# Expert rows of a decoder layer: the last two slots returned through an array of their own

**Profile.** One profiled execution on the slowest core, in us unless ns is written; L12 is line 12 of the kernel. 1 busy time (PEld: TensorE's weight loads), 2 busy tenths in 40 slices (PEclk: granted clock), 3 DMA queues, 4 the chain that ended last, 5 costly groups with the idle time before them and its releaser, 6 DMA issues.

```text
span 251.2 us, 5531 instructions
## 1 busy us (share of the span) xinstructions
PE 210.0 (84%) x1381; PEld 155.8 (62%) x1382; DVE 141.7 (56%) x561; ACT 116.2 (46%) x280; POOL 122.6 (49%) x153
## 2 busy tenths in 40 slices
PE   0799999697988979787986799699999999997830
PEld 0246765354544535455665589599999999976310
DVE  0338999787879787974676643334444334321340
ACT  2386267535345454515632355455555666500270
POOL 8005011515766574838655675445556665570350
PEclk9999999999999999999997799999999999999795
DMA  7999995070715344331014123212222222116641
GB/s 177 304 326 321 335 313 168 1 235 1 218 58 170 105 139 136 115 120 53 30 48 118 38 72 84 78 44 86 84 84 84 76 84 66 38 50 177 167 115 52
DMA packets 31540, 31.20 MB, mean 124 GB/s; under 512 B 3408, under 2 KB 27984, under 8 KB 31424
## 3 DMA queue, kind: packets, MB, share of 16 engines
q1 hardware_dynamic: 26224, 23.66, 32.2%
q0 software_dynamic: 2528, 5.22, 6.3%
q10 hardware_dynamic: 2768, 2.08, 3.2%
HBM read 13.13 MB, written 16.78 MB: 119 GB/s over the span
## 4 chain that ended last, share of the span: by engine, by line
PE 44%; POOL 10%; DVE 9%; issue 7%; ACT 5%; DMA 3%; POOLq 1%; ACTq 1%; DVEq 0%
PE ps L824 16%; PE ps L808 5%; PE ps L810 4%; PE ps L809 4%; POOL x_rows L511 4%; POOL rstd L484 2%; PE ps L624 2%; PE ps L873 2%; DMA y_in<-y_rows 2%; PE ps L794 2%; ACT pay L941 2%; PE ps L632 2%; PE ps L641 2%; PE ps L609 2%; ACT x L919 1%
## 5 line engine op out<-in xcount | busy, mean ns | idle before, releaser
L559 POOL DMA_INDIRECT y_rows<-prod,ridx x46 | 44.2, 960 | 34.1 <-DVE ridx L1435 25.3
L1030 ACT ACTIVATE g_sb<-ps,b_sb 128x256 f32<-128x256 f32 x92 | 36.1, 475 | 29.7 <-PE ps L810 29.7
L824 PE MATMUL ps<-w_sb,g_sb 128*128 x368 | 45.1, 276 | 0.0
L824 PEld LDWEIGHTS ps<-w_sb,g_sb 128*128 128x128 f32 x368 | 42.9, 192 | 0.6 <-issue 0.2
L511 POOL DMA_INDIRECT x_rows<-pay,rowi x32 | 34.5, 1078 | 15.1 <-issue 7.3
L1445 DVE TENSOR_TENSOR ysum<-ps,b_sb 128x256 f32<-128x256 f32 x23 | 9.8, 425 | 45.1 <-PE ps L824 45.1
L624 PE MATMUL ps<-kv,upto 128*128 128x512 f32 x64 | 32.6, 613 | 0.9 <-DVE kv L1092 0.9
L808 PE MATMUL ps<-xeT,w_hi 128*128 128x256 f16 x92 | 25.7, 280 | 3.9 <-ACT g_sb L1030 1.5
L810 PE MATMUL ps<-xeT,w_lo 128*128 128x256 f16 x92 | 25.7, 279 | 0.0
L809 PE MATMUL ps<-xeT,w_hi 128*128 128x256 f16 x92 | 25.7, 279 | 0.0
L1126 DVE TENSOR_TENSOR prod<-qn,ps 128x512 f32<-128x512 f32 x32 | 21.6, 683 | 1.6 <-DVE qn L1113 0.9
(11 more groups left out here) (164 smaller groups left out, 383.7 us busy)
## 6 DMA issues: line engine op xcount, KB each, us to landing
x_rows<-padding SPq DMA_DIRECT2D x9, 1040.0 KB, 6.7
kv<-x_rows SPq DMA_DIRECT2D x23, 130.0 KB, 2.1
w_raw<-w_dram SPq DMA_DIRECT2D x1, 2048.0 KB, 9.9
xT_sb<-xT_dram SPq DMA_DIRECT2D x8, 128.0 KB, 4.0
x_sb<-x_dram SPq DMA_DIRECT2D x8, 128.0 KB, 2.9
x_all<-pay SPq DMA_DIRECT2D x8, 128.0 KB, 2.2
x_rows<-padding SPq DMA_DIRECT2D x1, 910.0 KB, 4.9
ctx_sb<-ctxT_dram ACTq DMA_DIRECT2D x1, 768.0 KB, 6.5
```

Source lines behind the costliest of these rows:

```text
L559: pool.indirect_dma_start(y_rows, bass.IndirectOffsetOnAxis(ap=ridx[r][:, t:t + 1], axis=0), y_sb[r][:, t, :], None).then_inc(returned[r], 16)
L824: last = pe.matmul(y_bank(j, r)[:, t * P:(t + 1) * P], g, w2_sb[:, bass.ds(e * FF + f * P, P)], start=(f == 0), stop=(f == FC - 1))
L1030: act.activation(g_sb[r % 2][:, f * ET:(f + 1) * ET], h_bank(j, r)[f], ACT.Gelu, bias=b1_sb[:, bass.ds(e * FC + f, 1)], scale=1.0 / W1_SCA ...
```

**Timings so far.**

- time, median of 3 runs: 251.89 us (250.22 to 253.44)
- profiled execution: 252.94 us, span 251.2 us
- TensorE, VectorE, ScalarE, GpSimd busy: 84%, 56%, 46%, 49% of the span
- scatters of results, x46: 44.2 us on GpSimd, 0.96 us each
- stretch 228 to 236 us: DMA engines 98% busy, 260 GB/s; granted clock of TensorE 0.85
- stretch 200 to 220 us: TensorE busy 19.95 of 20 us; DMA engines 22% busy
- wait of SyncE for the scatters, before it loads `y_in`: 18.5 us
- wait of SyncE for the last scatters into `x_rows`: 7.2 us
- last five store issues of SyncE: 238.63 to 245.8 us

**Computes.**

```python
x = _layernorm(x + attention(x))
x = _layernorm(x + cross_attention(x, ctx_768))
# feed-forward, per token:
gate_scores = softmax(xf @ gate_w, axis=-1)
topk_scores, topk_idx = top_k(gate_scores, 2)
topk_scores = topk_scores / sum(topk_scores)
h = gelu(einsum('td,edf->etf', xf, w1) + b1[:, None, :])
y = einsum('etf,efd->etd', h, w2) + b2[:, None, :]
out = einsum('kt,ktd->td', topk_scores.T, y[topk_idx.T, tok[None, :]])
x = _layernorm(x + out)
```

**Change tried.** The scatters of slots 0 to 20 still go to `y_rows`. Slots 21 and 22 go to a new array `y_last` with one row for each token: slot 21 writes its rows there, and slot 22, which may hold the other row of the same token, adds to them, once slot 21's have landed. The return address loses the bit that names the choice for these two slots. Rows that nobody writes must be zero, so `y_rows` (two clears of 1 MB) and `y_last` (two of 1 MB) are cleared from `y_in`, which GpSimd sets to zero at the start. `y_rows` is loaded when slot 20 is back, VectorE adds its two halves, TensorE adds that to the residual in PSUM with filler products between, and last comes 1 MB of `y_last`, one product a group. Group 0 now goes the same way as the others.

```diff
--- before.py
+++ after.py
@@ -62,6 +62,9 @@
 
     x_rows = nc.dram_tensor("x_rows", (EXPERTS * CAP + DUMMIES * ET, ROW), F32, kind="Internal").ap()
     y_rows = nc.dram_tensor("y_rows", (TOP * T + PADS * P, P), F32, kind="Internal").ap()
+    LAST = SLOTS - 2
+    assert TOP == 2 and T & (T - 1) == 0 and PADS * P == T
+    y_last = nc.dram_tensor("y_last", (3 * T, P), F32, kind="Internal").ap()
 
     with ExitStack() as ctx:
         def sb(name, shape, dt=F32):
@@ -190,7 +193,7 @@
 
         y_in = sb("y_in", [P, TOP, TILES, P])
         z1 = w1_raw[:, 0:TILES * P].rearrange("p (t d) -> p t d", d=P)
-        z0 = w1_raw[:, TILES * P:2 * TILES * P].rearrange("p (t d) -> p t d", d=P)
+        z_in = w1_raw[:, TILES * P:2 * TILES * P].rearrange("p (t d) -> p t d", d=P)
         st3 = sb("st3", [P, TILES, 6])
         mv3 = sb("mv3", [P, TILES, 2])
         ve3 = sb("ve3", [P, TILES])
@@ -260,7 +263,9 @@
         returned = [sem(f"returned{r}") for r in range(RING)]
         GROUPS = [(0, 3), (3, 7), (7, 11), (11, 14), (14, TILES)]
         ld_y = [sem(f"ld_y{q}") for q in range(len(GROUPS))]
-        z1_ok, z_ok, z_ps = sem("z1_ok"), sem("z_ok"), sem("z_ps")
+        ld_z = [sem(f"ld_z{q}") for q in range(len(GROUPS))]
+        zero_ok, late, z1_ok, z_ps = sem("zero_ok"), sem("late"), sem("z1_ok"), sem("z_ps")
+        zeroed = [sem(f"zeroed{k}") for k in range(2)]
         zsteps, mv3_ok, ve3_ok, rstd3_ok, nmr3_ok, o_ok, stored = (
             sem(n) for n in ("zsteps", "mv3_ok", "ve3_ok", "rstd3_ok", "nmr3_ok", "o_ok", "stored"))
 
@@ -273,6 +278,7 @@
         fill_dram = x_rows[0:EXPERTS * CAP, :].rearrange("(e k p t) c -> p k e (t c)", e=EXPERTS, t=2, p=P)
         out_dram = out.rearrange("(t p) d -> p t d", p=P)
         y_dram = y_rows[0:TOP * T, :].rearrange("(k t p) d -> p k t d", k=TOP, p=P)
+        z_dram = y_last[0:T, :].rearrange("(t p) d -> p t d", p=P)
 
         def pipeline(eng, step):
 
@@ -337,14 +343,26 @@
         def z(q, t):
 
             t0 = GROUPS[q][0]
-            return bank[q - 1][:, (t - t0) * P:(t - t0 + 1) * P] if q else z0[:, t, :]
+            return bank[q][:, (t - t0) * P:(t - t0 + 1) * P]
 
         def load_results(eng, k):
 
             for r in range(RING):
-                eng.wait_ge(returned[r], 2 * 16 * len(range(r, SLOTS, RING)))
+                eng.wait_ge(returned[r], 2 * 16 * len(range(r, LAST, RING)))
             for q, (t0, t1) in enumerate(GROUPS):
                 eng.dma_start(y_in[:, k, t0:t1, :], y_dram[:, k, t0:t1, :]).then_inc(ld_y[q], 16)
+
+        def load_late(eng, k):
+
+            eng.wait_ge(late, 2 * 16 * (SLOTS - LAST))
+            for q, (t0, t1) in enumerate(GROUPS):
+                if q % 2 == k:
+                    eng.dma_start(z_in[:, t0:t1, :], z_dram[:, t0:t1, :]).then_inc(ld_z[q], 16)
+
+        def clear(eng, rows, signal):
+
+            eng.dma_start(rows.rearrange("(p r) d -> p (r d)", p=P),
+                          y_in[:, 0, :, :].rearrange("p t d -> p (t d)")).then_inc(signal, 16)
 
         block = ctx.enter_context(nc.Block())
 
@@ -391,9 +409,13 @@
                 if at(n, 1) or at(n, 2):
                     fill(2 * n - 1, 1, n - 1)
                     fill(2 * n, 0, n)
+                    if at(n, 2):
+                        sp.wait_ge(zero_ok, 1)
+                        clear(sp, y_rows[0:T, :], zeroed[0])
                 elif at(n, PAIRS - 1):
                     sp.dma_start(x_rows[EXPERTS * CAP:, :].rearrange("(r p t) c -> p r (t c)", p=P, t=2),
                                  padding[:, 0:2 * DUMMIES, :].rearrange("p (r t) c -> p r (t c)", t=2)).then_inc(spare_ok, 16)
+                    clear(sp, y_rows[T:TOP * T, :], zeroed[0])
                 elif at(n, 0):
                     fill(0, 0, 0)
                 else:
@@ -422,6 +444,8 @@
             keep_x2(PAIRS - 1, 1, 2)
             for j in range(RING, EARLY):
                 load_row(j, j // RING, j % RING)
+            clear(sp, y_last[0:T, :], zeroed[1])
+            clear(sp, y_last[TOP * T:TOP * T + PADS * P, :], zeroed[1])
             sp.wait_ge(table_ok, 4)
             for p in range(2):
                 sp.wait_ge(filled[p], 16 * len(range(p, CHUNKS, 2)))
@@ -431,6 +455,7 @@
             expert_tiles(sp, load_row)
 
             load_results(sp, 0)
+            load_late(sp, 0)
             for q, (t0, t1) in enumerate(GROUPS):
                 sp.wait_ge(o_ok, t1)
                 sp.dma_start(out_dram[:, t0:t1, :], o_sb[:, t0:t1, :]).then_inc(stored, 16)
@@ -521,6 +546,7 @@
 
             pool.dma_start(y_rows[TOP * T:TOP * T + P, :], ident[:, :]).then_inc(scattered[1], 16)
             pool.sem_inc(sent, 1)
+            pool.memset(y_in[:, 0, :, :], 0.0).then_inc(zero_ok, 1)
 
             def step(n, p, h, s0, s1, s2, s3, s4):
                 if at(n, 1):
@@ -555,9 +581,20 @@
 
             def give_back(j, i, r):
                 wait_apart(pool, (yw_ok, 2 * (j + 1)), (ridx_ok, j + 1))
-                for t in range(2):
-                    pool.indirect_dma_start(y_rows, bass.IndirectOffsetOnAxis(ap=ridx[r][:, t:t + 1], axis=0),
-                                            y_sb[r][:, t, :], None).then_inc(returned[r], 16)
+                if at(j, 0):
+                    pool.wait_ge(zeroed[0], 2 * 16)
+                if at(j, LAST):
+                    pool.wait_ge(zeroed[1], 2 * 16)
+                if at(j, LAST + 1):
+                    pool.wait_ge(late, 2 * 16)
+                for t in range(2):
+                    rows = bass.IndirectOffsetOnAxis(ap=ridx[r][:, t:t + 1], axis=0)
+                    if at(j, LAST + 1):
+                        pool.indirect_dma_start(y_last, rows, y_sb[r][:, t, :], None, compute_op=ALU.add).then_inc(late, 16)
+                    elif at(j, LAST):
+                        pool.indirect_dma_start(y_last, rows, y_sb[r][:, t, :], None).then_inc(late, 16)
+                    else:
+                        pool.indirect_dma_start(y_rows, rows, y_sb[r][:, t, :], None).then_inc(returned[r], 16)
 
             for j in range(EARLY):
                 give_back(j, j // RING, j % RING)
@@ -859,20 +896,29 @@
                     layer2(j - 1, (j - 1) // RING, (j - 1) % RING, experts[(j - 1) % RING])
             expert_tiles(pe, expert_tile, behind=1)
 
+            def keep_running(count):
+
+                for _ in range(count):
+                    pe.matmul(XB[1][:, 0:ET], w1_hi[:, 0:P], w1_hi[:, 0:ET], start=True, stop=True)
+
+            def into(q, tiles, first, final):
+
+                t0, t1 = GROUPS[q]
+                return pe.matmul(bank[q][:, 0:(t1 - t0) * P], ident[:, :], tiles[:, t0:t1, :], start=first, stop=final)
+
             for p in range(2):
                 pe.wait_ge(kept[p], 16 * (PAIRS // 2 + 1))
-            for q, (t0, t1) in enumerate(GROUPS):
-                if q:
-                    pe.matmul(bank[q - 1][:, 0:(t1 - t0) * P], ident[:, :], x2_all[:, t0:t1, :], start=True, stop=False)
-            for _ in range(60):
-                pe.matmul(XB[1][:, 0:ET], w1_hi[:, 0:P], w1_hi[:, 0:ET], start=True, stop=True)
-            for q, (t0, t1) in enumerate(GROUPS):
-                if q:
-                    pe.wait_ge(ld_y[q], 16 * TOP)
-                    for k in range(TOP):
-                        last = pe.matmul(bank[q - 1][:, 0:(t1 - t0) * P], ident[:, :], y_in[:, k, t0:t1, :],
-                                         start=False, stop=(k == TOP - 1))
-                    last.then_inc(z_ps, 1)
+            for q in range(len(GROUPS)):
+                into(q, x2_all, True, False)
+            keep_running(12)
+            for q in range(len(GROUPS)):
+                keep_running(6)
+                pe.wait_ge(z1_ok, q + 1)
+                into(q, z1, False, False)
+            keep_running(16)
+            for q in range(len(GROUPS)):
+                pe.wait_ge(ld_z[q], 16)
+                into(q, z_in, False, True).then_inc(z_ps, 1)
 
         @block.scalar
         def _(act):
@@ -1045,6 +1091,7 @@
             expert_tiles(act, expert_tile)
 
             load_results(act, 1)
+            load_late(act, 1)
             for q, (t0, t1) in enumerate(GROUPS):
                 act.wait_ge(nmr3_ok, q + 1)
                 act.wait_ge(rstd3_ok, q + 1)
@@ -1432,7 +1479,11 @@
             def take_returns(j, i, r):
                 dve.wait_ge(ld_row[r], 16 * (i + 1))
                 at_least(dve, returned[r], 2 * 16 * i)
-                dve.tensor_copy(ridx[r][:, :], xrow[r][:, :, RETURN].bitcast(I32)).then_inc(ridx_ok, 1)
+                if at(j, LAST) or at(j, LAST + 1):
+                    dve.tensor_scalar(ridx[r][:, :], xrow[r][:, :, RETURN].bitcast(I32), 4 * T - 1 - T, None,
+                                      ALU.bitwise_and).then_inc(ridx_ok, 1)
+                else:
+                    dve.tensor_copy(ridx[r][:, :], xrow[r][:, :, RETURN].bitcast(I32)).then_inc(ridx_ok, 1)
```

(14 more changed lines are left out.)

**Effect.** Run time went up by 2.1%.

The changed kernel takes 256.38 us (median of 4 runs, 255.13 to 256.96) against 252.35 us of the kernel before on the same chip (4 runs, 250.22 to 253.44). The ratio is 1.0208, with a 95% interval of 1.0154 to 1.0263. It is slower by 4.0 us by the medians. The ratio and its interval leave out a kernel's slower executions, so the ratio is a little above that of the two medians (1.016), here as in the experiments. The profiled execution took 256.37 us, with a span of 254.4 us against 251.2.

A forecast was written before the change was run, and what follows sets the result against it. The tail's serial chain, last scatter landing before 2 MB of loads and TensorE's summing, was taken to set the end; earlier loading against a later last slot moved the last activations from 245.4 to 243.6, net about -2: 250.0 us, range 247.0 to 253.5.

The forecast's parts named there:

- Loading starts at slot 20, about 5 us sooner.: Tail: most loading starts once slot 20's rows are back, 219.44 + 0.96 + 2.2, about 222.6 us instead of 227.5.
- The clears cost 0 us.: Upstream: four 1 MB clears, some 7 us each, fall where DMA is idle or rows are prefetched, costing 0 us.
- Slot 21 back, two adding scatters, last rows asked for at 231.6.: Tail: slot 21 lands at 227, two adds of 1.26 us plus 2.2 us landing give 231.6, against 227.3 before.
- Only one product a group is left behind the last rows.: Tail, TensorE: behind the last 1 MB, one product per group instead of two; first group near 234, last near 237.
- The full clock that the sum counted on: Tail, TensorE: products behind the last 1 MB run at full clock because filler products run up to them.
- From about 237.5 us, 16 activations of 0.38 us end near 243.6.: Tail: all groups' statistics run at GpSimd's and ScalarE's pace, ending near 243.6 us against 245.4 before.
- The other side: Tail: adds compete with 2 MB of loads, slots 21, 22 land 2 to 3 us later; about 255 us; slower chance 0.06.

**Why the prediction was wrong.**

**The outcome has two causes.** The change made the kernel 4.0 us slower (256.38 against 252.35 us, ratio 1.0208) where 250.0 us was forecast. The larger cause that the traces show is the tail: measured from the second scatter of slot 20, it takes 33.89 us instead of 31.76. The first group's normalisation can now start only when all 2 MB of early rows have been loaded and summed, and then all five groups run one behind the other. In six traces with this tail (the changed kernel and five variants of it) the time from the first group's statistics, the first step of its layer norm, to the end is 16.0 us each time; to match the kernel before, they would have to start 15.7 us after slot 20's second scatter, and the changed kernel starts them at 17.86. The other cause is the place of two of the clears. With them moved from 144 to 106 us, and nothing else, the ratio to the kernel before fell from 1.0208 to 1.0107 (intervals 1.0154 to 1.0263 and 1.0050 to 1.0164), and the slots' rows were turned at their old distances. The four clears alone, in the kernel before, cost 2.75 us by the medians (254.15 against 251.40), about as much as the tail, and some 1.5 us between executions of the same mean granted clock. The traces of kernels with the clears there show 0.6 to 1.25 us of that in the expert stage; where the rest goes stays open.

**"Loading starts at slot 20, about 5 us sooner."** Right in size, 4.6 us: the 2 MB were asked for 3.43 us after slot 20's second scatter instead of 8.03. Two errors cancelled in it. The sum added 2.2 us for landing behind the 0.96 us of the issue, though the 2.23 us of the trace before already count from the issue; and the rows then took 3.41 us from their issue. But little of the gain came through. The loads started beside scatters, and the last of the 2 MB was added near 234.3 us, some 10 us after they were asked for; before, 2 MB took about 8.

**"The clears cost 0 us."** This step failed. The clears' own times were near the 7 us assumed (medians 8.8 us for `y_rows`, 5.8 for `y_last`). I had checked that the transfers would end before slot 5's rows are needed, but not what else moves meanwhile. While 2 MB were being written (144 to 151 us, at over 400 GB/s from 145 to 150), the scatters into the expert rows took 5.2 us to land (2.4 with the clears moved), slot 5's rows were asked for at 153.4 us instead of 151.8 in the kernel before, and TensorE stood for 0.68 us on nothing that the profile names, just behind slot 3's turn. Such a gap, 0.67 to 0.99 us long, stands in each of the six traces with clears at that place, and in neither of the two without. The Trainium skill's page "Runtime: NRT & Kernel Launch", under "Instruction fetch mechanics", says that an engine's sequencer fetches its instructions through a DMA queue of its own; a late fetch is one possible cause. No run here shows that it is one, and none of the six traces has an instruction packet inside its gap, so the cause of the gap stays open.

**"Slot 21 back, two adding scatters, last rows asked for at 231.6."** They were asked for at 234.40. Taking off the 1.07 us by which slot 20's scatter itself was later, the step was 1.7 us short. Most of that, 1.1 us, is the price of the add: an adding scatter held GpSimd for 1.61 to 1.72 us, not 0.96, and without any load beside it the add still took 1.6. The wait for slot 21's rows was sized nearly right: it held GpSimd up for 3.81 us (1.54 without the loads), where the sum had 3.5.

**Was that wait the cause?** No. With slot 22 writing plainly to an array of its own and waiting for nothing, the kernel took 256.51 us; with slot 22 waiting but writing plainly, 256.30. Its last scatter, issued into the traffic of the loads, landed 7.0 and 6.3 us after its issue, instead of 2.23 in the kernel before, so the request for the last rows moved by only 1.2 and 0.7 us. The Trainium skill's page "DMA: Bandwidth & Descriptors", section "Queues, rings and completion order", says that each DMA engine takes turns between its queues, a packet at a time; the trace agrees that the scatters share the engines with the loads and don't pass them (7.0 and 6.3 us against 2.23).

**"Only one product a group is left behind the last rows."** True, but TensorE takes them in the order of the program. The first product of the last rows stood behind the sums of all five groups of early rows and 16 fillers. With those 16 also left out of the kernel whose slot 22 neither waits nor adds, the first statistics came 2.3 us sooner, and the tail ended 2.3 us sooner. It still took 32.65 us. The full clock that the sum counted on came true: from 234 to 240 us TensorE's granted clock was 1.00 (2.4 GHz), with these 16 fillers and without them, where it was 0.74 in the kernel before, whose TensorE had stood idle for 2.27 us ahead of its sums.

**"From about 237.5 us, 16 activations of 0.38 us end near 243.6."** This step failed too, at both ends: they ran from 240.81 to 248.67. Taking off the 1.07 us, they began 2.2 us late and took 7.9 us instead of 6.1, which makes the 4.0 us by which the forecast of the tail was short. ScalarE did not set the pace. Each group of four goes from VectorE (mean and variance) to GpSimd (1.3 us for the power) and back, and only one group is under way at a time, 1.93 us each. In the kernel before, the first two groups went through this while the others' rows were being summed. With the 2 MB of early loads left out altogether the tail still took 31.98 us, no less than the 31.76 of the kernel before: wait, add, 1 MB, fillers and five groups in a row fill it by themselves.

**The other side.** The sentence on how the kernel could be slower named about 255 us, with slots 21 and 22 landing late for the adding and the traffic. The time was near, in part by luck. Landing in traffic was real: in the changed kernel slot 21's last scatter landed 4.8 us after its issue and slot 22's 4.1, instead of 2.23. But it did not set the end: neither leaving out the add (256.30 us) nor the wait and the add together (256.51 us) brings the time back.

**What to carry to other kernels.**

Before splitting a final load in an early big part and a late small part, ask whether the work behind it can be split too. Here no group of the last norm could finish before the late part, so the overlap that the old order had (two groups' norms beneath the others' sums) was traded for an earlier load that nobody could use. No run put a group back ahead of the late part, so that such an order would pay is not shown. Put a clear where nothing else uses the DMA engines, not merely where its result isn't yet needed; and price small indirect transfers by their landing time in the traffic that they will meet.

**What the runs showed of the hardware that was not expected.**

- An indirect scatter with an add held GpSimd for 1.59 to 1.72 us, a plain one of the same size for 0.96, with or without other traffic.
- A plain scatter landed 2.23 us after its issue alone, and 6.3 to 7.0 us after it beside 2 MB of loads. Slot 21's, issued just before the loads, held GpSimd up for 1.53 us when the loads were asked for 0.70 us after their last issue, and for 3.62 and 3.81 us when it was 0.30 and 0.31 us. In these three traces a few tenths went with the side of the traffic on which a small transfer landed.
- Clears of 1 MB in rows of 8 KB, from the on-chip buffer to DRAM, moved over 400 GB/s (145 to 150 us in the changed kernel). TensorE stood for 0.67 to 0.99 us on nothing named in each of the six traces in which they ran beside the expert stage, and not in the other two.
- The start of the kernel varies by itself: TensorE's second projection began between 17.31 and 19.00 us in eight traces, seven of them of programs that do the same work up to there. Differences under 2 us are read only from marks inside the kernel.
- TensorE's granted clock was 0.50 (1.2 GHz) from 138 to 140 us in seven of eight traces and 1.00 in the eighth, whose program is the changed one up to slot 20. From 130 to 134 us TensorE had been busy for 2.0 to 2.4 us in the seven and 1.9 in the eighth. From slot 0's turned rows to slot 3's it took 11.0 to 11.1 us at the low clock and 9.17 at the high one.
